# Second-layer attention: two ScalarE passes over the scaled similarity replaced by one GpSimd operation

### What is the reference?

```python
def laplacian_attn_fn(x):
    mu = math.sqrt(0.5)
    std = math.sqrt(0.25 * math.pi)
    return (1.0 + jax.lax.erf((x - mu) / (std * math.sqrt(2.0)))) * 0.5
...
qk = silu(x @ wqk + bqk)
q = qk * gamma[0] + beta[0]
k = qk * gamma[1] + beta[1]
v = silu(x @ wv + bv)
sim = jnp.einsum('bid,bjd->bij', q, k) * (1.0 / S)
sim = sim + rel_pos_bias(S, rel_bias, DIM_QK ** 0.5)[None, :, :]
attn = laplacian_attn_fn(sim)
attn = jnp.where(causal_mask[None, :, :], 0.0, attn)
return jnp.einsum('bij,bjd->bid', attn, v)
```

### What was edited?

Lower and shift leave ScalarE. GpSimd gets one operation with two additions, -0.75 and then 2^-26, on the same buffer in place. It waits for the raise and signals z ready for the reciprocal and the gelu. In GpSimd's order the operation of unit i+1 stands ahead of the product of unit i.

```diff
-            def lower_z(i):
-                if i < NU:
-                    act.wait_ge(z1_sb, i + 1)
-                    nc.scalar.activation(z_of(i), z_of(i), ACT.Identity, bias=z_shift[:, 0:1]).then_inc(z_mid, 1)
-            def shift_z(i):
-                if i < NU:
-                    act.wait_ge(z_mid, i + 1)
-                    nc.scalar.activation(z_of(i), z_of(i), ACT.Identity, bias=z_shift[:, 1:2]).then_inc(z_ok, 1)
             raise_z(0)
             raise_z(1)
-            lower_z(0)
-            shift_z(0)
             for i in range(NU):
                 n = UNITS[i][4]
-                lower_z(i + 1)
                 act.wait_ge(z_ok, i + 1)
                 if i >= 2:
                     act.wait_ge(w_ok, i - 1)
                 nc.scalar.activation(gelu_sb[:, i % 2, 0:n], z_sb[i % 3][:, 0:n], ACT.Gelu).then_inc(gelu_ok, 1)
                 raise_z(i + 2)
-                shift_z(i + 1)
...
+            def settle_z(i):
+
+                if i < NU:
+                    z = z_sb[i % 3][:, 0:UNITS[i][4]]
+                    pool.wait_ge(z1_sb, i + 1)
+                    nc.gpsimd.tensor_scalar(z, z, -0.75, 2.0 ** -26, ALU.add, ALU.add).then_inc(z_ok, 1)
+
+            settle_z(0)
             for i in range(NU):
                 n = UNITS[i][4]
+                settle_z(i + 1)
                 pool.wait_ge(gelu_ok, i + 1)
                 pool.wait_ge(recip_ok, i + 1)
                 if i >= 2:
```

More of the change, by code:

```diff
@@ L403, in mega_kernel @@
         z1_sb = sem("z1_sb")
-        z_mid = sem("z_mid")
         z_ok = sem("z_ok")
```

### What did one profiled run look like?

One profiled execution on the slowest core, in us unless ns is written; L12 is line 12 of the kernel. 1 busy time (PEld: TensorE's weight loads), 2 busy tenths in 40 slices (PEclk: granted clock), 3 DMA queues, 4 the chain that ended last, 5 costly groups with the idle time before them and its releaser, 6 DMA issues.

```text
span 1340.1 us, 16468 instructions
## 1 busy us (share of the span) xinstructions
PE 812.2 (61%) x4182; PEld 571.1 (43%) x4182; DVE 823.3 (61%) x2350; ACT 520.3 (39%) x1133; POOL 644.4 (48%) x668
## 2 busy tenths in 40 slices
PE   3456888878675212212547836766567597777770
PEld 1124444544354211111535624544333497777760
DVE  2897778787734267777723357999621854444436
ACT  3356556565465200000023316777443014444440
POOL 1898898898945100000067622444310006777770
PEclk9778889889887555555568959999797558999995
DMA  3855455453300510000051120000000001111116
GB/s 95 218 125 133 92 121 126 94 128 76 97 17 0 136 45 0 0 0 0 0 163 42 38 73 0 1 1 1 24 24 17 1 0 39 49 49 47 49 47 190
DMA packets 68044, 79.00 MB, mean 59 GB/s; under 512 B 7400, under 2 KB 42608, under 8 KB 67984
## 3 DMA queue, kind: packets, MB, share of 16 engines
q1 hardware_dynamic: 61328, 64.66, 19.3%
q0 software_dynamic: 6656, 13.64, 3.4%
HBM read 31.16 MB, written 13.57 MB: 33 GB/s over the span
## 4 chain that ended last, share of the span: by engine, by line
POOL 26%; PE 25%; issue 19%; DVE 18%; ACT 5%; DMA 5%; SPq 1%; DVEq 0%; POOLq 0%; ACTq 0%
PE ps L737 5%; POOL top_d L1919 4%; POOL x_rows L1909 4%; POOL decays L1810 4%; DVE hid L1607 4%; POOL norm_rs L1789 3%; PE ps L919 3%; PE ps L968 2%; POOL R L1862 2%; PE ps L800 2%; POOL moe_d L1879 2%; POOL arena L1810 2%; ACT xn L1040 2%; POOL arena L1801 1%; PE ps L714 1%
## 5 line engine op out<-in xcount | busy, mean ns | idle before, releaser
L1862 POOL DMA_INDIRECT R<-tokens_d,routed_token x32 | 31.1, 972 | 236.8 <-DVE routed_token L1534 227.9
L1909 POOL DMA_INDIRECT x_rows<-y_d,hid x72 | 79.6, 1105 | 114.8 <-DVE hid L1727 93.2
L800 PE MATMUL ps<-search,cols 128*128 128x16 f32 x112 | 34.0, 384 | 135.4 <-DVE xT L1467 135.4
L1119 ACT ACTIVATE xT<-ps,vectors 128x512 f32<-128x512 f32 x8 | 6.2, 775 | 247.9 <-PE ps L825 247.9
L1810 POOL TENSOR_TENSOR arena<-decay_rows,q_quads 128x512 f32<-128x512 f32 x64 | 80.8, 1274 | 26.1 <-DVE decay_rows L1332 21.2
L651 PE MATMUL ps<-small,xn 128*128 128x128 f32 x160 | 31.6, 332 | 93.6 <-ACT xn L1040 79.0
L800 PEld LDWEIGHTS ps<-search,cols 128*128 128x128 f32 x112 | 28.0, 310 | 141.6 <-DVE xT L1467 141.6
L1607 DVE RECIPROCAL hid<-hid 128x512 f32<-128x512 f32 (+3 forms) x32 | 83.1, 2619 | 7.5 <-ACT hid L1169 7.2
L737 PEld LDWEIGHTS ps<-ffn_w,hid 128*128 128x128 f32 x512 | 75.3, 234 | 28.3 <-issue 20.8
L1040 ACT ACTIVATE xn<-R,norm_nb,norm_rs 128x128 f32<-128x128 f32 x160 | 64.8, 481 | 55.2 <-POOL norm_nb L1793 55.2
L737 PE MATMUL ps<-ffn_w,hid 128*128 128x128 f32 x512 | 80.2, 324 | 8.8 <-issue 4.6
(11 more groups left out here) (264 smaller groups left out, 2198.2 us busy)
## 6 DMA issues: line engine op xcount, KB each, us to landing
moe_w<-v_sb SPq DMA_DIRECT2D x128, 256.0 KB, 5.1
X<-in_L_attn_x_dram SPq DMA_DIRECT2D x4, 512.0 KB, 6.2
moe_w<-in_L_ffn_w_dram SPq DMA_DIRECT2D x8, 256.0 KB, 4.7
moe_w<-in_L_ffn_w_dram SPq DMA_DIRECT2D x1, 2048.0 KB, 10.0
tokens_d<-R SPq DMA_DIRECT2D x1, 2048.0 KB, 9.0
decay_rows<-in_L_ffn_W_dram SPq DMA_DIRECT2D x1, 2048.0 KB, 10.2
R<-moe_d SPq DMA_DIRECT2D x4, 512.0 KB, 6.1
y_d<-xn SPq DMA_DIRECT2D x8, 256.0 KB, 2.3
```

The costliest lines, as they stand in the source:

```text
L800: m = nc.tensor.matmul(ps_fm[:, 0:16], cols[:, COUNT:COUNT + 1].to_broadcast([P, P]), digit_hot, start=True, stop=True)
L1909: nc.gpsimd.indirect_dma_start(out=block_x[:, b % 4, :], out_offset=None, in_=y_d, in_offset=bass.IndirectOffsetOnAxis(ap=token_of[:, b:b ...
```

### How fast was the old version?

| | us |
|---|---|
| median of three runs | 1342.7 (1341.98 to 1345.41) |
| profiled execution: time, span | 1342.0, 1340.1 |
| VectorE busy in the span | 823.3 (61%) |
| TensorE busy in the span | 812.2 (61%) |
| GpSimd busy in the span | 644.4 (48%) |
| ScalarE busy in the span | 520.3 (39%) |

### What was expected?

VectorE's reciprocals were taken to set the pace where the change acts. Run-down stalls of +5 to +11 us, less the start's gain, gave +3.4 to +10; +5.5 was taken: 1348.2 us, range 1344.5 to 1353.5.

### Did it help?

Slower: a run takes 1.3% more time than it did.

The kernel took 1360.28 us (1357.37 to 1362.17, four runs) against 1342.63 us before: ratio 1.0126, 95% interval 1.0100 to 1.0151. It is 1.3% slower. The profiled execution took 1357.4 us, with a span of 1355.4 us.

The account below looks back on a forecast made before the run.

Parts of the forecast that it names:

- What bounds the stage: Where the change acts, VectorE's gapless reciprocals set the pace; removing two ScalarE passes, 0.7 us each, gives back almost nothing.
- Where the time is lost: Run-downs 384, 256, 128, 512: stalls of 1.3 to 2.2 us, up to 0.7 before; seven together +5 to +11 us.
- The length of the pass: GpSimd's new pass: 0.3 to 0.46 us for 128 columns, 0.6 to 1.27 for 512, taken nearer the mask's rate.
- the case of a 1.27 us pass: Slowest 512-wide pass considered, at the two-input product's rate; upper end of the forecast loss, +10 us.
- the forecast's own sum: Seven run-downs' extra stalls, +5 to +11 us, less the gain at the start: +3.4 to +10 us.
- The waits ahead of the 256 and 128 units: In run-downs, z of the 128 unit comes about 0.4 us after the 256 reciprocal, behind the 384 product and mask.
- The start: First reciprocal waits for one raise and one GpSimd pass, not two raises and two ScalarE passes: 0.9 to 1.6 us earlier.

### Why was the prediction wrong?

The prediction was slower by 5.5 us, to 1348.2 us, in a range from 1344.5 to 1353.5. Measured were 17.7 us more, 1360.3 us.

**Main cause.** The kernel is 1.3% slower because GpSimd's new pass over z (the operation with two additions) takes 1.92 us for 512 columns and stands in one chain with GpSimd's products and masks. VectorE, whose reciprocals set the pace of this stage, waits for that chain in every run-down, the place where the units of z get narrower (384, 256, 128 columns) before the next 512-wide one. VectorE's waits for z went from 2.5 to 17.7 us, without that at the start, and the stage, from the first reciprocal to the last, from 123.8 to 141.6 us. With one of the two additions left on ScalarE the pass took 1.49 us and the stage 135.8 us; with the remaining addition then written as one of two tensors, the second a broadcast column, the pass took 1.04 us and the stage 130.7 us.

**What bounds the stage: right.** VectorE's reciprocals ran back to back before but for 2.5 us of waits, so ScalarE's passes were nearly all off the path. ScalarE's busy time in the stage was halved, from 94 to 48 us, and the stage grew.

**Where the time is lost: right.** It was forecast that 512-wide units in a row would hide the pass, and that the run-down 384, 256, 128 followed by a 512 would not. In the trace all of VectorE's waits for z but the first stand there. Seven run-downs with a successor wait 2.63 us each, or 2.18 where VectorE's addition of the attention result (0.55 us) gives slack: 4 x 2.63 + 3 x 2.18 = 17.1 us, and the last one, which has no successor, 0.6 us. The size was not right: the forecast had 0.7 to 1.6 us more than before for each of the seven, and measured were some 2.0 us more for four and 2.2 us for three.

**The length of the pass: wrong, and this is the step that failed.** It was put between the mask's rate and the product's, 0.6 to 1.27 us for 512 columns, since it reads one tensor and the product two, and taken nearer the mask, which has a row for 128 columns only (0.29 us). Measured were 1.92 us. The two-input product takes 1.27 us for the same columns, so a scalar operation that reads less took half as long again. The second addition is not all of it: with one addition instead of two it still took 1.49 us. The upper end of the forecast loss, 10 us, was the case of a 1.27 us pass; between the measured passes each 0.1 us of length was worth 1.1 to 1.35 us of stage (5.1 us for 0.45, 5.8 us for 0.43), so 1.92 us lies beyond any case that was worked out. Put into the forecast's own sum, the measured 1.92 and 0.64 us (512 and 128 columns), in place of 1.27 and 0.46, lengthen each of the seven run-downs by 0.83 us, and with the measured 0.3 us gained at the start the sum is about +17 us instead of +10 (an estimate). The measured +17.7 us is not quite made up like that: the waits grew by 15.2 us, and 2.4 us are VectorE's busy time, which grew because reciprocals no longer overlap after a wait, a term that the forecast put at nothing.

The Trainium skill, "GPSIMD Engine Reference", section 4.1, has elementwise operations with two inputs about twice as slow on GpSimd as on VectorE, and those with one input at roughly line-rate. By that rule the pass would have been shorter than the product. This trace disagrees: 1.92 us and, with one addition, 1.49 us, against 1.27 us.

**The waits ahead of the 256 and 128 units.** The forecast had about 0.4 us for the 128 and none for the 256. Measured were 0.19 us (none where the addition gives slack) and 0.43 us: with the longer pass VectorE waits one unit earlier. With the 1.04 us pass the 256 unit had no such wait. With the masks taken out of the changed kernel, 0.29 us each, these waits were gone, the stage was 135.9 us and the kernel 1353.2 us. So it is the chain that counts and not the pass alone; for the pass and the masks it is shown that their length costs time, for the products it was not tried.

**The start.** The first reciprocal was to start 0.9 to 1.6 us sooner. Its wait fell only from 4.72 to 4.41 us: the pass, 1.92 us, ate most of what the two ScalarE passes and the second raise (ScalarE's reading of the next unit) had cost. Again the same term.

**What else could have been it.** A slower VectorE: its 512-wide reciprocal, one input, takes 3295 ns with GpSimd 45% busy before and 88% after, where it doesn't follow a wait. The Trainium skill, "SBUF — State Buffer", section "Who interferes with whom", says that a VectorE instruction with at most one SBUF input does not contend with GpSimd unless it runs in a 2-port mode. The trace agrees: 3295 ns in both. GpSimd's load alone: with the pass moved one unit earlier in GpSimd's order, the load stayed at 123 us and the stage fell to 131.6 us. So 10.0 of the 17.8 us come from the pass of this length standing in this place. What was left then showed as 10.6 us of waits for the product, which that order delays.

**Not explained.** With the pass one unit earlier the kernel took 1355.8 us, by the medians some 6 us more than its stage accounts for (13.7 against 7.8 us over before). The interval of the ratio reaches down to 7.9 us, so the excess is barely beyond the noise. In its profiled execution TensorE's granted clock was 0.61 of full speed in a stretch behind the stage, where the changed kernel had 0.89; what sets it there was not tried.

### What carries over to other kernels?

Taking work from an engine with time to spare gained nothing here, and giving it to another one lost time, because the new owner's order put the work into a chain that the pacing engine waits for. Check the narrowest step, not the mean: here a product and a pass for 512 columns, 1.27 + 1.92 us, just fit into the 3.21 us from one 512-wide reciprocal to the next, and the run-down to 128 columns had no room for its chain. Take the duration of an operation from a row of the same form on the same engine; where there is none, leave the range open upwards, above the dearest neighbour.

### What did the runs show of the hardware?

On GpSimd, f32, 128 partitions, the scalar form was dearer than the form with two tensors. For 512 columns: tensor_scalar with two additions 1.92 us, with one 1.49 us, tensor_tensor with two full tensors (a product) 1.27 us, and tensor_tensor with a broadcast column (an addition) 1.04 us. For 128 columns the same four took 0.64, 0.53, 0.46 and 0.40 us. So from 128 to 512 columns each further column cost (1.92 - 0.64) / 384 = 3.3 ns, and 2.5, 2.1 and 1.7 ns: a second addition cost 0.8 ns a column, and adding a constant was cheapest when it was read as a broadcast column.
